# Products on TensorE in three pauses ahead of the main loop of a small vision transformer

**Profile.** How to read it: one execution, slowest core, us unless ns; L and a number is a source line. 1 busy time by engine, 2 the same in 40 slices (tenths; PEclk the granted TensorE clock), 3 DMA queues, 4 the chain that set the end, 5 groups by cost and what they waited for, 6 DMA issues and landing times.

```text
span 496.8 us, 10310 instructions
## 1 busy us (share of the span) xinstructions
PE 426.1 (86%) x3352; PEld 327.8 (66%) x3352; DVE 359.6 (72%) x956; ACT 277.6 (56%) x495; POOL 198.0 (40%) x252
## 2 busy tenths in 40 slices
PE   0993133686999999999999999999999999998797
PEld 0993122443587777777777878787787677685665
DVE  6462034769798889889898989898988968584432
ACT  1330011363677776777677777777676675766231
POOL 5877423415343443525262534444252515021400
PEclk9998555678799999999999999999999999999999
DMA  7545006325151425254352626252534535100001
GB/s 177 132 108 145 14 17 127 82 66 127 34 111 51 122 89 130 95 112 119 88 140 68 160 67 168 92 131 79 128 105 102 127 83 134 42 2 17 14 2 29
DMA packets 28003, 45.14 MB, mean 91 GB/s; under 512 B 6754, under 2 KB 21912, under 8 KB 27976
## 3 DMA queue, kind: packets, MB, share of 16 engines
q1 hardware_dynamic: 25496, 41.94, 33.8%
q0 software_dynamic: 1424, 2.07, 1.9%
q10 hardware_dynamic: 1056, 0.79, 0.7%
HBM read 30.34 MB, written 12.58 MB: 86 GB/s over the span
## 4 chain that ended last, share of the span: by engine, by line
PE 47%; DVE 23%; issue 9%; POOL 2%; ACT 1%; POOLq 0%; DVEq 0%; ACTq 0%
PE PS L1042 42%; DVE negmax L855 10%; DVE shift L867 4%; PE PS L1209 2%; PE PS L1229 2%; POOL i_p L541 1%; DVE sc_p L924 1%; DVE st_p L907 1%; DVE r_p L811 1%; PE PS L1222 1%; DVE recip L897 1%; DVE mv_p L913 1%; DVE sc_p L795 1%; DVE sc_p L805 1%; PE PS L1323 0%
## 5 line engine op out<-in xcount | busy, mean ns | idle before, releaser
L855 DVE TENSOR_REDUCE negmax<-PS 128x4 f32<-128x1024 f32 x96 | 116.5, 1216 | 19.3 <-PE PS L1042 19.3
L1042 PE MATMUL PS<-qk 96*128 96x256 bf16 (+1 forms) x768 | 120.6, 282 | 5.8 <-DVE negmax L855 4.7
L583 ACT ACTIVATE probs<-PS 128x1024 f32<-128x1024 f32 x96 | 96.0, 1020 | 46.5 <-PE PS L1042 46.0
L1042 PE MATMUL PS<-xnT,mw_sb 96*128 96x250 f32 x384 | 92.5, 378 | 0.9 <-ACT xnT L611 0.7
L1042 PEld LDWEIGHTS PS<-qk 96*128 96x128 bf16 (+1 forms) x768 | 71.7, 100 | 31.4 <-issue 8.9
L1042 PEld LDWEIGHTS PS<-xnT,mw_sb 96*128 96x128 f32 x384 | 68.0, 190 | 9.4 <-issue 1.1
L567 ACT ACTIVATE hid<-PS,mb_sb 128x250 f32<-128x250 f32 x96 | 44.7, 466 | 52.5 <-PE PS L1042 52.5
L1042 PE MATMUL PS<-mw_sb,hid 128*128 128x192 f32 x384 | 73.7, 330 | 0.0
L1042 PEld LDWEIGHTS PS<-mw_sb,hid 128*128 128x128 f32 x384 | 62.1, 190 | 6.7 <-issue 5.8
L1042 PE MATMUL PS<-probs,vals 128*32 128x256 f32 x768 | 52.5, 391 | 0.8 <-ACT probs L583 0.7
L547 POOL TENSOR_TENSOR sc_n<-sc_n,neg_half 128x2 f32<-128x2 f32 x16 | 11.1, 692 | 72.1 <-DVE sc_n L984 72.1
(11 more groups left out here) (175 smaller groups left out, 681.1 us busy)
## 6 DMA issues: line engine op xcount, KB each, us to landing
qk<-parts SPq DMA_DIRECT2D x192, 96.0 KB, 3.0
parts<-room SPq DMA_DIRECT2D x48, 192.0 KB, 2.9
aw_sb<-in_aw SPq DMA_DIRECT2D x20, 288.0 KB
out<-o_sb SPq DMA_DIRECT2D x16, 96.0 KB, 3.5
out<-o_sb SPq DMA_DIRECT2D x16, 91.5 KB
mw_sb<-in_mw SPq DMA_DIRECT2D x2, 576.0 KB
hid<-in_x SPq DMA_DIRECT2D x1, 768.0 KB, 6.9
zall<-aw_sb ACTq DMA_DIRECT2D x2, 384.0 KB
```

The source lines that it names most:

```text
L583: nc.scalar.activation(probs[:, u % 4, :, :, :].rearrange("p a c n -> p (a c n)"), PS[:, 2 * (u % 2):2 * (u % 2) + 2, :].rearrange("p a n ...
L855: V.tensor_reduce(negmax[:, 2 * u:2 * u + 2, :], PS[:, 2 * (u % 2):2 * (u % 2) + 2, :].rearrange("p a (c n) -> p a c n", c=NC), AX.X, ALU. ...
L1042: return T.matmul(o_, l, r, start=first, stop=final)
```

**Starting point.**

| what | value |
|---|---|
| median of 3 executions | 501.15 us (498.53 to 501.77) |
| profiled execution: time, span | 498.53 us, 496.8 us |
| PE busy | 426.1 us, 86% |
| DVE busy | 359.6 us, 72% |
| ACT busy | 277.6 us, 56% |
| POOL busy | 198.0 us, 40% |
| mean granted clock of TensorE | 0.931 |

**Reference program.**

```python
def reference(x, ...):
    h = _L0_tok_ref(x, ...)                 # three levels of patches, gathered by index, times W, fused by Wf
    h = h + _L0_attn_ref(_layernorm(h), w_qkv, g_qkv, w_proj, g_proj)
    h = h + _L0_ffn_ref(_layernorm(h), ...)
    return h

def bitlinear(x, w, g):                     # used twice in the attention
    xn = rmsnorm(x, g)
    return einsum('bnc,oc->bno', activation_quant(xn), weight_quant(w))
```

**Patch.** A helper issues n products of `identb` (96 rows, bf16) with 512 columns of the rounded weights `wq` into PSUM bank 0. No instruction reads the results. It is called with 56 ahead of step -3, with 22 in step -3 after the product that makes the tokens, and with 16 in step -2 after the values.

```diff
             pe.wait_ge(s_wt, 8)
             pe.wait_ge(s_fw, 48)
 
+            def idle_work(n):
+
+                for _ in range(n):
+                    mm(PS[:, 0, :], identb[0:96, :], wq[:, 0, 0:512])
+
             def gates():
...
                         last.then_inc(v_ps, 1)
+                    if t == -2:
+                        idle_work(16)
...
                     last.then_inc(h_ps, 1)
+                if t == -3:
+                    idle_work(22)
                 score(4)
...
+            idle_work(56)
             steps(pe, body)
```

**After the run.** The kernel now needs 0.55% more time.

The kernel with the change takes 502.97 us (median of 21 executions), the kernel before 499.43 us (21 executions of its own). The ratio is 1.0055 (95% interval 1.0034 to 1.0075): the change makes the kernel about 2.7 us slower. The ratio leaves out long executions, five of the 21 with the change (512 to 514 us; the other sixteen have a median of 502.18 us) and one of 50 with the kernel before (511 us); whether the change makes them more frequent was not tested. The profiled execution of the changed kernel took 514.35 us; some 11 us of that arise behind 470 us, where its clock fell, so only the part up to 100 us is read here.

What follows compares the result with a forecast made beforehand. It took a chain across the engines before the loop as the bound, with TensorE one link at clock 0.50 from 59 to 97 us. Counting 3 to 4 us won and 3 to 5 lost, it gave 500.5 us, likely 496.5 to 504.0.

Steps and rivals of the forecast that it cites:

- the term for the first overrun: Pause ahead of the loop: the 56 products end at 61.5 to 63 us, so 2 to 4 us are lost.
- its own sum: Whole kernel: 3 to 4 us won and 3 to 5 lost, with 500.5 us given as the predicted time.
- the rounds, partly at full clock, would give 3 to 4 us: TensorE's chain work in three rounds, 59 to 97 us: 3 to 4 us won by the higher clock.
- Its upper bound for that gain: About 13 us of TensorE's work on the chain would halve at clock 1.00, giving at most about 6.5 us.
- about ten at half clock: Start of the 56, from about 48 us: the first ten or so products run at half clock.
- the wrong wait: Ahead of the loop: the 56 stand behind the wait for the weights, said to arrive between 46 and 48 us.
- the 22 would take about 4.8 us and fit their pause: Step -3: the 22 products take about 4.8 us in a pause of 5.87, which fits at clock 1.00.
- the clock would fall in step -2 and the 16 would overrun by up to 2 us: Step -2: the clock falls; the 16 take 5 to 7 us in a 4.86 us pause, losing up to 2.
- The way to the other side: Clock holds to 97 us, 6.5 us won, first overrun only 1 us: 495.5 us; faster by over 1% had 0.18.

**Why the prediction was wrong.**

The main cause of the outcome is the overrun of the 56 products ahead of the loop. They stand behind a wait for copies into `zall` (the operand of the token products) that land at 48.77 us, begin at 48.86 us with TensorE's clock at 0.50, and hold TensorE until 63.7 us; the input that the next work needs is ready at 58.8 us. The first transposition slips from 59.09 to 63.69 us, 4.6 us on the path that sets the end. With the same 56, 22 and 16 products, but the 56 ahead of that wait and of the wait for the last weights, where they start at 42.1 us, the kernel took 498.21 us, 0.9965 of before (0.9937 to 0.9992); with 26 in place of 56 it took 497.55 us (0.9951, 0.9921 to 0.9981); with the 56 alone 503.80 us (1.0069, 1.0041 to 1.0097). The change as made measured 1.0055 (1.0034 to 1.0075).

Where each kernel stands, from the traces (us): the first transposition of the tokens, which begins the first round, and the transposition of the integers that begins the second, third and fourth. A round is one pass of the chain through TensorE, VectorE, ScalarE and GpSimd. The last column is the time from the first to the fourth.

| kernel | first round | second | third | fourth | first to fourth |
|---|---|---|---|---|---|
| before | 59.09 | 67.80 | 81.08 | 93.39 | 34.30 |
| the change | 63.69 | 71.38 | 85.35 | 96.59 | 32.90 |
| 56 moved ahead | 58.19 | 66.95 | 79.29 | 89.73 | 31.54 |
| 26 for 56 | 59.04 | 66.78 | 79.90 | 90.29 | 31.25 |
| 56 alone | 63.81 | 71.49 | 84.76 | 97.06 | 33.25 |

Two steps of the prediction failed: the term for the first overrun was too small, and the time it gave did not follow from its own sum. Point by point:

- The prediction said that the rounds, partly at full clock, would give 3 to 4 us. That was right, at its lower end. In the trace of the change the first round is 1.02 us shorter (7.69 against 8.71) and the third 1.07 us (11.24 against 12.31). In the second the integers are ready 0.9 us sooner after its start. That makes 3.0 us.
- Its upper bound for that gain, 6.5 us with the clock at 1.00 throughout, is more than the runs show. With the 56 moved ahead, TensorE's work in the third round ran at 1.00, and the round took 10.44 us against 12.31, 1.9 us less. Twice that, for the second and the third round, and 1.0 us for the first give an estimated 4.8 us.
- It said that the 56 would overrun by 2 to 4 us, ending at 61.5 to 63 us. This term was mis-sized: the overrun is 4.6 us. It took them to begin at about 48 us and to run about ten at half clock, a number for which it gave no row. They began at 48.86 us, and the clock rose only at about 54.5 us (0.54 in the mean from 54.0 to 54.5 us, 1.00 from 54.5 to 55.0), after 5.6 us of unbroken products, that is after some thirteen of 427 ns. The later start costs 0.9 us and the three further products at half clock 0.6 us. It also named the wrong wait: the transfers that it read between 46 and 48 us are the copies into `zall`; the weights had landed at 40.98 us.
- It said that the 22 would take about 4.8 us and fit their pause. They took 4.91 us and left 1.11 us of it.
- It said that the clock would fall in step -2 and the 16 would overrun by up to 2 us. That was right: TensorE was busy 0.86 and 0.71 of 2 us in the stretches before and in which the clock fell, the 16 took 6.83 us, and they held TensorE until 85.35 us where the integers were ready at 83.70 us, about 1.6 us.
- The sum was the second error. It set 3 to 4 us won against 3 to 5 lost, half a microsecond lost in the middle, and then gave 500.5 us, 0.65 us below the 501.15 us of before. Measured in the trace it is 3.0 won against 4.6 + 1.6 = 6.2 lost, so 3.2 us late at the fourth round (96.59 against 93.39). The executions without a profile agree: 0.55% of 499.43 us is 2.7 us. The kernel came out slower, where it had been put down as slightly faster.
- The way to the other side that the prediction named (the whole gain, a short overrun, 495.5 us) did not happen with 56 products. Without the overrun the gain showed: 3.05 us between the first transposition and the fourth round with 26 products, 2.76 us with the 56 moved ahead. In the time of the whole kernel it is 0.49% and 0.35% of 500.41 us, 2.5 and 1.8 us.

The price of one product agrees with the Trainium skill. Its page "TensorE: Matmul & The Clock Gate", section "Wait — 56ns, not 53.3ns?", gives 426.7 ns from start to start for 512 columns at the lower clock and 215.7 ns at the higher. Here the 16, nearly all at 0.50, took 6.83 us, 427 ns each, and the 56 that began at 42.1 us with the clock at 1.00 took 12.26 us, 219 ns each with the end of the last one in it. How many products fit a pause therefore changes by a factor of two with the clock.

The effect of the 16 alone was not timed. In the trace they delay the second round by 1.6 us, and the third, which follows them, is 1.07 us shorter.

**What to carry to other kernels.**

Work that is added only to keep the clock up must be priced at the clock it starts with; whatever outlasts the pause is added to the path in full. Look up in the trace which wait holds it, and put it ahead of waits that it doesn't need, directly behind the last real work, while the clock is still up; behind a wait, count it at the lower rate until the rise and leave a margin. Moved up in this way, the same products turned 0.55% of loss into 0.35% of gain.

**What was not expected of the hardware.**

In the change and in the kernel with 26 products the clock rose only at about 54.5 and 54.9 us, though TensorE had been wholly busy since 48.86 and 49.31 us, for 5.6 us in both; about ten products at half clock had been assumed, and it was some thirteen. That number is not fixed either. In the change TensorE worked without a break from 78.09 us, and the clock rose between 85.0 and 85.5 us, some 7 us later; with the 56 moved ahead it worked so from 73.62 us, and the clock rose between 77.0 and 77.5 us, under 4 us later. And with the 56 moved ahead the clock fell within the pause of 3.8 us behind 12 us of products at full clock: it was 0.70 in the mean from 56 to 58 us and 0.50 from 58 to 60 us.
